# A two-block diffusion transformer on one core: set-up and loads re-laid, the attention's normalising multiplication on GpSimd

### What does this kernel compute?

```python
# 16 sequences, 128 tokens, 256 channels, 16 heads of 16; all float32
m = silu(mod) @ w_ada + b_ada                        # shifts, scales and gates, one row for each sequence
h = _ln(x) * (1 + sc_msa) + sh_msa
x = x + g_msa * (self_attn(h) @ w_so + b_so)         # block S: softmax over 128 keys
h = _ln(x) * (1 + sc_mca) + sh_mca
x = x + g_mca * (topk_cross_attn(h, context) @ w_co + b_co)   # block X: softmax over the 16 largest of 128 scores
h = _ln(x) * (1 + sc_mlp) + sh_mlp
x = x + g_mlp * ((silu(h @ w_m1a) * (h @ w_m1b)) @ w_m2 + b_m2)   # block M, hidden width 1024
q = ada_ln(x, cond, Wss_q); kv = ada_ln(context, cond, Wss_kv)
x = x + softmax(q @ k.T / 4) @ v @ Wp + bp           # block L: cross attention, 16 heads
```

### What was edited?

- The numbers of `DUE` are new for all parts, so every engine's order and the rooms in PSUM are new (five of the rows of the table are shown below). The part `scale` is split in three: `unturn` on VectorE (transposition and reciprocal), `divide` on GpSimd (the multiplication), `scale` on VectorE (second transposition). Each attention has its own tiles for them.
- SyncE asks for five x tiles and three context tiles ahead of the large weights, and the loads stand in another order; the x ring has seven places instead of six. The gates are stored by ScalarE's queue, and the first three gate tiles of S are loaded ahead of the weights of M.
- The bias rows are turned in two transpositions: the 24 rows of `b_ada` and `b_qkv` first, and all 60 later. They and silu(cond) are turned in the score room.
- The 24 transpositions that precede the set-up are replaced by two times 4 products.
- The value operand has 17 columns for each head (16 values and a one) instead of 32, and is not zeroed.

```diff
-Q_COL = {"S": 26, "X": 32, "L": 38}
-K_COL = {"S": 28, "X": 34, "L": 40}
-V_COL = {"S": 30, "X": 36, "L": 42}
+
+SS_COL = 24
+Q_COL = {"S": 18, "X": 32, "L": 38}
+K_COL = {"S": 20, "X": 34, "L": 40}
+V_COL = {"S": 22, "X": 36, "L": 42}
 M1_COL = 44
+NFIRST = 24
 NBIAS = 60
 
 DENSE_BANKS, PROB_PAIRS, LEFT_ROOMS = 4, 2, 3
-WARM_TURNS = 24
-X_RING, CTX_RING, GATE_RING, MASK_RING, GLU_RING = 6, 4, 3, 2, 2
-X_FIRST, CTX_FIRST = 3, 2
+X_RING, CTX_RING, GATE_RING, MASK_RING, GLU_RING = 7, 4, 3, 2, 2
+X_FIRST, CTX_FIRST = 5, 3
...
-    "mods S": (740,),
-    "mods X": (2028,),
-    "stats S": (1212, 1268, 1771, 1827, 2172, 2990, 15797, 20425, 21189, 25272, 28982, 33902, 37584, 43030, 43873, 49023),
-    "score S": (2548, 2985, 4509, 6501, 8701, 11510, 18630, 22418, 24833, 26868, 32202, 35433, 39180, 44335, 45941, 50804),
-    "gated L": (15116, 19824, 20514, 24651, 28334, 33122, 36967, 42429, 43272, 48293, 53767, 56751, 59800, 60877, 61504, 62503),
+    "mods S": (550,),
+    "mods X": (1920,),
+    "stats S": (2340, 2508, 2691, 3083, 3511, 3850, 4319, 19612, 21175, 25487, 31418, 32783, 35519, 41880, 43883, 44329),
+    "score S": (3882, 4275, 6036, 6614, 8814, 9819, 11365, 21599, 24209, 26810, 33076, 34001, 37845, 44297, 44995, 47160),
+    "gated L": (16985, 20544, 24807, 30262, 31669, 34918, 41166, 43162, 43654, 50548, 53211, 56690, 61508, 61860, 62998, 63291),
...
-        v_one = {k: sb(f"v_one_{k}", P, KV_RING[k], H, 32) for k in ATT}
+        v_one = {k: sb(f"v_one_{k}", P, KV_RING[k], H, D + 1) for k in ATT}
...
             sp.dma_start(cond, a["cond_1024"]).then_inc(cond_loaded, 16)
+            load_bias_rows(sp, a["L0_xcond_b_ada"], 0, first_rows_loaded)
             sp.dma_start(w_ada[:, :, 0:2 * C], ada[:, :, 0:2 * C]).then_inc(ada_loaded["S"], 16)
             load_x(sp, 0)
             sp.dma_start(w_qkv[:], chunks(a["L0_xcond_w_qkv"])).then_inc(w_loaded["qkv"], 16)
-            load_ctx(sp, 0)
-            sp.dma_start(ss_kv, chunks(a["L1_xcond_Wss_kv"])).then_inc(ada_loaded["C"], 16)
-            sp.dma_start(w_kv[:], chunks(a["L0_xcond_w_kv"])).then_inc(w_loaded["kv"], 16)
+            load_bias_rows(sp, a["L0_xcond_b_qkv"], 18, first_rows_loaded)
             load_x(sp, 1)
             sp.dma_start(w_ada[:, :, 2 * C:3 * C], ada[:, :, 2 * C:3 * C]).then_inc(ada_loaded["gate"], 16)
             sp.dma_start(w_so[:], chunks(a["L0_xcond_w_so"])).then_inc(w_loaded["so"], 16)
...
             sp.dma_start(gate_bias, gate_chunks.partition_broadcast(B)).then_inc(rows16_loaded, 16)
             for k, v in enumerate((a["L0_xcond_b_so"], a["L0_xcond_b_co"], a["L0_xcond_b_m2"])):
                 sp.dma_start(out_bias[:, k], v.partition_broadcast(B)).then_inc(rows16_loaded, 16)
-            sp.dma_start(w_q[:], chunks(a["L0_xcond_w_q"])).then_inc(w_loaded["q"], 16)
+            load_ctx(sp, 0)
+            sp.dma_start(ss_kv, chunks(a["L1_xcond_Wss_kv"])).then_inc(ada_loaded["C"], 16)
+            sp.dma_start(w_kv[:], chunks(a["L0_xcond_w_kv"])).then_inc(w_loaded["kv"], 16)
+            load_x(sp, 2)
             sp.dma_start(l_kv[:], chunks(a["L1_xcond_Wkv"])).then_inc(w_loaded["lkv"], 16)
             load_ctx(sp, 1)
-            load_x(sp, 2)
+            sp.dma_start(w_q[:], chunks(a["L0_xcond_w_q"])).then_inc(w_loaded["q"], 16)
+            load_x(sp, 3)
             sp.dma_start(w_ada[:, :, 3 * C:6 * C], ada[:, :, 3 * C:6 * C]).then_inc(ada_loaded["X"], 16)
             sp.dma_start(w_co[:], chunks(a["L0_xcond_w_co"])).then_inc(w_loaded["co"], 16)
+            load_ctx(sp, 2)
+            load_x(sp, 4)
+            sp.wait_ge(gates_stored["S"], 16)
+            for n in range(GATE_RING):
+                load_gate(sp, "S", n)
             sp.dma_start(w_ada[:, :, 6 * C:9 * C], ada[:, :, 6 * C:9 * C]).then_inc(ada_loaded["M"], 16)
             sp.dma_start(w_m1[:], chunks(a["L0_xcond_w_m1"])).then_inc(w_loaded["m1"], 16)
             sp.dma_start(w_m2[:], chunks(a["L0_xcond_w_m2"])).then_inc(w_loaded["m2"], 16)
...
+            nc.gpsimd.memset(silu_t[:], 0.0).then_inc(silu_zeroed, 1)
...
-            for k in ATT:
-                for r in range(KV_RING[k]):
-                    nc.gpsimd.memset(v_one[k][:, r], 0.0).then_inc(zeros_step, 1)
-                    if k == "S" and r == 0:
-                        nc.gpsimd.memset(max_parts["S"][:], 0.0).then_inc(zeros_ready, 1)
-            for k in "XL":
-                nc.gpsimd.memset(max_parts[k][:], 0.0).then_inc(zeros_ready, 1)
-            pool.wait_ge(zeros_step, sum(KV_RING[k] for k in ATT))
...
+                if name == "divide":
+                    k = of[0]
+                    if n:
+                        pool.wait_ge(o_t_ready, nth(f"scale {k}", n - 1))
+                    pool.wait_ge(inv_done, nth(f"unturn {k}", n))
+                    for c in range(CK):
+                        e = nc.gpsimd.tensor_tensor(
+                            o_norm[k][:, c].rearrange("p b o e -> p o b e"), o_turned[k][:, 2 * c:2 * c + 2, :, 0:D],
+                            inv[k][:, 2 * c:2 * c + 2].unsqueeze(3).broadcast_to([P, 2, GROUPS, D]), ALU.mult)
+                    e.then_inc(o_normed, 1)
...
+            at = NFIRST
+            for v in (a["L1_xcond_bss_q"], a["L1_xcond_bss_kv"], a["L0_xcond_b_q"], a["L0_xcond_b_kv"],
+                      a["L1_xcond_bq"], a["L1_xcond_bkv"], a["L0_xcond_b_m1"]):
+                at = load_bias_rows(act, v, at, rows_loaded)
...
+                if name == "gate_store":
+                    k = of[0]
+                    act.wait_ge(gate_ready, nth(f"gate_out {k}", 0))
+                    act.dma_start(gates_dram[GATE[k]], gate_rows[:, GATE[k]]).then_inc(gates_stored[k], 16)
...
+            def first_cols():
+
+                dve.wait_ge(setup_turned, 2)
+                nc.vector.tensor_copy(bias_cols[:, 0:NFIRST], score_room[:, P:P + NFIRST]).then_inc(cols_step, 1)
+                dve.wait_ge(cols_step, 1)
+                dve.wait_ge(consts_step, 4)
+                ada = bias_cols[:, 0:18].rearrange("p (k m) -> p k m", m=6)
+                to_ada = mod_bias[:, 0:12].rearrange("p (k m) -> p k m", m=4)
+                nc.vector.tensor_scalar(to_ada[:, :, 0:2], ada[:, :, 2:4], 1.0, None, ALU.add)
+                nc.vector.tensor_copy(to_ada[:, :, 2:4], ada[:, :, 0:2])
+                q_bias_of("S").then_inc(cols_ready, 1)
+
+            def other_cols():
+                dve.wait_ge(setup_turned, 3)
+                nc.vector.tensor_copy(bias_cols[:, NFIRST:NBIAS], score_room[:, 2 * P + NFIRST:2 * P + NBIAS]).then_inc(cols_step, 1)
+                dve.wait_ge(cols_step, 2)
...
+                    if NTH[full, 0] == 0:
+                        first_cols()
+                    if NTH[full, 0] == 1:
+                        other_cols()
...
+                if name == "unturn":
+                    k = of[0]
+                    d = dense_bank[DENSE[f"value {k}", n][0]]
+                    if n:
+                        dve.wait_ge(o_normed, nth(f"divide {k}", n - 1))
+                    dve.wait_ge(value_done, nth(f"value {k}", n))
+                    nc.vector.transpose(o_turned[k][:].rearrange("p j b e -> p (j b e)"), d[:]).then_inc(o_taken, 1)
+                    dve.wait_ge(o_taken, nth(full, n))
+                    nc.vector.reciprocal(inv[k][:].rearrange("p j b -> p (j b)"),
+                                         o_turned[k][:].rearrange("p j b e -> p (j b) e")[:, :, D]).then_inc(inv_done, 1)
                 if name == "scale":
                     k = of[0]
-                    d = dense_bank[DENSE[f"value {k}", n][0]]
-                    dve.wait_ge(value_done, nth(f"value {k}", n))
-                    nc.vector.transpose(o_turned[:].rearrange("p j b e -> p (j b e)"), d[:]).then_inc(o_taken, 1)
-                    dve.wait_ge(o_taken, nth(full, n))
-                    nc.vector.reciprocal(inv[:].rearrange("p j b -> p (j b)"),
-                                         o_turned[:].rearrange("p j b e -> p (j b) e")[:, :, D]).then_inc(inv_done, 1)
-                    dve.wait_ge(inv_done, nth(full, n))
-                    for c in range(CK):
-                        e = nc.vector.tensor_tensor(
-                            o_norm[:, c].rearrange("p b o e -> p o b e"), o_turned[:, 2 * c:2 * c + 2, :, 0:D],
-                            inv[:, 2 * c:2 * c + 2].unsqueeze(3).broadcast_to([P, 2, GROUPS, D]), ALU.mult)
-                    e.then_inc(o_normed, 1)
-                    dve.wait_ge(o_normed, nth(full, n))
+                    dve.wait_ge(o_normed, nth(f"divide {k}", n))
                     if n:
                         dve.wait_ge(out_done, nth(f"out {k}", n - 1))
                     nc.vector.transpose(o_t[:, ATT[k]].rearrange("p c t -> p (c t)"),
-                                        o_norm[:].rearrange("p c b o e -> p (c b o e)")).then_inc(o_t_ready, 1)
+                                        o_norm[k][:].rearrange("p c b o e -> p (c b o e)")).then_inc(o_t_ready, 1)
...
```

(169 more changed lines are left out.)

8 lines of the change are left out of this document (removed), and 222 rows, old and new, of the table DUE.

### Where does the old version spend its time?

One profiled execution on the slowest core, in us unless ns is written; L12 is line 12 of the kernel. 1 busy time (PEld: TensorE's weight loads), 2 busy tenths in 40 slices (PEclk: granted clock), 3 DMA queues, 4 the chain that ended last, 5 costly groups with the idle time before them and its releaser, 6 DMA issues.

```text
span 665.7 us, 20762 instructions
## 1 busy us (share of the span) xinstructions
PE 597.2 (90%) x7672; PEld 510.3 (77%) x7672; DVE 518.5 (78%) x2183; ACT 398.2 (60%) x978; POOL 344.7 (52%) x613
## 2 busy tenths in 40 slices
PE   6689968889999999999998999889999999998984
PEld 4468757778888788787876879778897888797862
DVE  4175989968789597997998898998496899695442
ACT  1246857365685666773854857565766675764641
POOL 4353345363945537546446576427646554746520
PEclk7879999999999999999999999999999999999995
DMA  9950110101010210102002100101100100000000
GB/s 298 380 167 18 33 41 2 35 17 48 19 41 17 58 42 17 58 2 65 10 10 65 33 25 27 42 2 41 57 2 21 30 18 1 27 2 9 3 17 16
DMA packets 19634, 30.27 MB, mean 45 GB/s; under 512 B 1987, under 2 KB 11087, under 8 KB 19279
## 3 DMA queue, kind: packets, MB, share of 16 engines
q1 hardware_dynamic: 19424, 28.93, 14.0%
q10 hardware_dynamic: 111, 0.03, 0.0%
HBM read 26.75 MB, written 2.20 MB: 43 GB/s over the span
## 4 chain that ended last, share of the span: by engine, by line
DVE 51%; PE 27%; issue 7%; POOL 6%; ACT 4%; SPq 3%; DMA 2%; ACTq 0%; POOLq 0%; DVEq 0%
DVE arena L838 10%; DVE arena L850 9%; DVE top L834 7%; DVE next L846 7%; PE dense_bank L1073 4%; PE score_room L997 3%; PE dense_bank L1037 3%; DVE max_parts_S L809 3%; PE dense_bank L1062 3%; DVE max_parts_L L809 3%; PE dense_bank L971 2%; DVE o_turned L856 2%; PE score_room L1012 2%; PE dense_bank L983 2%; DVE ln_stats L799 2%
## 5 line engine op out<-in xcount | busy, mean ns | idle before, releaser
L680 ACT ACTIVATE probs<-score_room 128x1024 f32<-128x1024 f32 x96 | 96.1, 1033 | 63.7 <-PE score_room L1025 36.1
L1073 PE MATMUL dense_bank<-h_t_M,w_m 128*128 128x128 f32 x1024 | 124.2, 277 | 2.4 <-ACT h_t_M L627 2.4
L1073 PEld LDWEIGHTS dense_bank<-h_t_M,w_m 128*128 128x128 f32 x1024 | 118.8, 192 | 5.8 <-issue 3.9
L699 ACT ACTIVATE arena<-dense_bank,bias_cols 128x128 f32<-128x128 f32 x256 | 73.5, 374 | 50.0 <-PE dense_bank L1073 49.8
L576 POOL TENSOR_SCALAR arena<-arena 128x512 bf16<-128x512 f32 x64 | 39.7, 624 | 70.5 <-DVE arena L850 69.5
L850 DVE MATCH_REPLACE8 arena<-next,arena 128x128 f32<-128x128 f32 x256 | 67.7, 276 | 0.0
L838 DVE MATCH_REPLACE8 arena<-top,arena 128x128 f32<-128x128 f32 x256 | 67.7, 276 | 0.0
L567 POOL TENSOR_TENSOR x_in<-x_in,gated 128x256 f32<-128x256 f32 x48 | 34.8, 728 | 55.3 <-DVE gated L884 55.2
L834 DVE MAX8 top<-arena 128x8 f32<-128x128 f32 x256 | 55.0, 277 | 6.3 <-ACT arena L665 6.3
L538 POOL TENSOR_SCALAR ln_cols<-ln_mv 128x1 f32<-128x1 f32 x80 | 15.5, 193 | 83.0 <-DVE ln_mv L801 81.8
L856 DVE STREAM_TRANSPOSE o_turned<-dense_bank 128x512 f32<-128x512 f32 x48 | 33.9, 706 | 27.3 <-PE dense_bank L1037 27.2
(11 more groups left out here) (160 smaller groups left out, 1433.1 us busy)
## 6 DMA issues: line engine op xcount, KB each, us to landing
gates<-gates_dram SPq DMA_DIRECT2D x48, 256.0 KB, 3.3
x_in<-in_x SPq DMA_DIRECT2D x16, 128.0 KB, 2.4
ctx_in<-in_ctx SPq DMA_DIRECT2D x16, 128.0 KB, 3.1
w_m<-in_L_xcond_w_m SPq DMA_DIRECT2D x1, 2048.0 KB, 16.0
out_y<-x_in SPq DMA_DIRECT2D x16, 128.0 KB, 1.7
arena<-in_L_xcond_w_ada SPq DMA_DIRECT2D x2, 768.0 KB, 9.5
w_m<-in_L_xcond_w_m SPq DMA_DIRECT2D x1, 1024.0 KB, 18.4
w_qkv<-in_L_xcond_w_qkv SPq DMA_DIRECT2D x1, 768.0 KB, 5.3
```

What stands on the lines that cost most here:

```text
L680: nc.scalar.activation(probs[:, pair[0], 1024 * u:1024 * u + 1024], score_room[:, 1024 * u:1024 * u + 1024], ACT.Exp).then_inc(probs_ready, 1)
L699: e = nc.scalar.activation(dst[:, P * j:P * j + P], d[:, P * j:P * j + P], ACT.Identity, bias=bias_cols[:, col + j:col + j + 1])
L1073: e = nc.tensor.matmul(d[:, P * j:P * j + P], w_m1[:, c, at:at + P], h_t["M"][:, n % H_RING["M"], c], start=(c == 0), stop=(c == CK - 1))
```

### What were the times without the change?

| what | before |
|---|---|
| time, median of 3 runs | 672.07 us |
| the profiled execution, own time | 667.88 us |
| its span | 665.7 us |
| TensorE matmuls (PE) busy | 597.2 us, 90% |
| VectorE (DVE) busy | 518.5 us, 78% |
| ScalarE (ACT) busy | 398.2 us, 60% |
| GpSimd (POOL) busy | 344.7 us, 52% |
| mean granted TensorE clock | 0.974 of full |

### What did the forecast say?

The kernel was taken as bound by TensorE fed through one fixed order. Sum: 672.1 - 6.3 (x tiles) + 2 (statistics) - 5 (idle time) + 1.5 (handover) = 664.3 us; predicted 665 us, range 654 to 678.

### Faster or slower?

The edit saved 3.6% of the run time.

The changed kernel takes 648.03 us (646.33 to 650.00), the kernel before, run beside it, 672.61 us (668.91 to 675.09): a ratio of 0.964, with a 95% interval of 0.9587 to 0.9693. It is 24.6 us faster, where 7 us were forecast. The profiled execution took 647.68 us, its span 645.7 us. The profiled execution of the kernel before took 667.88 us, 4.7 us less than its median, so the traces show 20.0 of the 24.6 us.

What follows compares the result with a forecast made beforehand.

Steps and rivals of the forecast that it cites:

- 5 of the 42.6 idle us back: TensorE between 50 and 645 us: new order and VectorE's lighter load return 5 of 42.6 us of idle time.
- VectorE's relief: Attention blocks: the multiplication takes 32.3 us from VectorE, which feeds many TensorE waits; counted within the 5 us.
- The start: Before 50 us: five x tiles asked for before the large weights save 6.3 us; later first statistics cost 2 us.
- the wait behind the fourth x tile: Start: VectorE waits 13.30 us for an x tile, holding TensorE 6.29 us; early loading should take 6.3 us away.
- later statistics: Start: first statistics stand behind the third modulation, 6 us later, but tiles then follow without a gap; charged 2 us.
- The first statistics: Start: put near 21 us instead of 14.81 us, behind the third modulation's weights, about 5 MB of loads.
- The handover: Each attention block: GpSimd's multiplication adds two crossings between engines, charged 1.5 us in all.
- The strongest way to slower: Statistics delay everything by their full 6 us; busy GpSimd holds output products 0.2 us in 48 blocks; about 678 us.
- GpSimd's price: Attention multiplication on GpSimd: 0.4 to 0.5 us each for 96, some 43 us more work there.
- 17 value columns instead of 32: Value product in attention: should not become shorter, as its moving side is unchanged.

### Why was the prediction wrong in size and right in direction?

**The main cause is the new order of the parts, by itself and as what makes the move to GpSimd pay.** The kernel went from 672.61 to 648.03 us, while TensorE's busy time stayed at 597.2 and 597.3 us, so only idle time went away (20.0 us of it between the two profiled executions): 1.8 us of it in the first 50 us, 14.6 us from 50 to 610 us, 3.7 us behind that. With everything new but the multiplication left on VectorE, the kernel took 659.63 us, 11.7 us less than the kernel before. With the old order and the multiplication on GpSimd it took 682.69 us, 11.3 us more. The same move is worth 11.6 us in the new order and costs 11.3 us in the old one. With the multiplication on GpSimd in both, the new order with its set-up is worth 34.7 us (682.69 to 648.03). The kernel with the old order had the old start as well, so this figure holds both; what puts the start low is that TensorE's idle time up to 110 us is 21.9 us before and 22.4 us after, and that early tiles gave the old order nothing (below). The clearest mark of the order is TensorE's wait for the turned attention output: 13.0 us before, 22.6 us in the old order with the move, 2.5 us in the new one.

**The step that failed is the term "5 of the 42.6 idle us back".** The prediction counted TensorE's idle time from 50 to 645 us and gave the new order and VectorE's relief together 5 us of it. From 50 us to the end that idle time fell by 18.3 us, from 53.3 to 35.0 us. The term was mis-sized: the prediction set it beside the 32.3 us of work that leaves VectorE and named no wait that would give the 5 us. The waits that fell are those that a fixed list makes: 13.0 to 2.5 us for the turned output, 9.4 to 3.0 us for the normalised tile. Those waits stood in the profile before the change, and a new order can take away any of them.

**The start was wrong, and its error went the other way.** The prediction took 6.3 us off for the wait behind the fourth x tile and put 2 us on for later statistics, 4.3 us in all; the first 50 us gave 1.8 us, and by 110 us nothing of it was left. In the changed kernel TensorE waits 5.07 and 3.72 us for modulation weights instead. The wait does not vanish with the tile. With the x tiles alone asked for early the kernel before took 671.60 us (671.35 us beside it), as VectorE then waited 12.84 us for a context tile. With the context tiles early as well it took 673.30 us (669.92 us beside it), as GpSimd waited 10.98 us for the gate tiles. The changed kernel asks for all three ahead of the large weights; with two x tiles and the first gate tiles put back behind them it takes 652.38 us, 4.4 us more, so in the new order this loading is worth something. The first statistics were put near 21 us and came at 23.68 us.

**VectorE's relief was seen, with too small a price.** In the changed kernel a dead multiplication of the same shape on VectorE, one whose result nobody reads, cost 17.1 us, half of its 33.9 us, though VectorE is busy only 75% of the span; that GpSimd's own multiplications then took 415 to 419 instead of 401 ns is under 2 us of it. A share of busy time doesn't tell the worth of an engine's time where every list is fixed and each wait of one engine is a place in the list of another.

**The handover was charged with 1.5 us in the new order.** No run took it away by itself. The wait that it would lengthen fell by 10.5 us, so it can't be seen there. The strongest way to slower had GpSimd hold the output products by 0.2 us in each of 48 blocks, 9.6 us. That is what the old order showed: with the multiplication on GpSimd this wait grew by 9.6 us, from 13.0 to 22.6 us, at 682.69 us. Whether the handover alone makes these 11.3 us is not shown, as a dead multiplication on GpSimd in the kernel before, for which nobody waits, cost 8.5 us by itself.

**Right were:** GpSimd's price, estimated at 0.4 to 0.5 us each, measured 401 ns for each multiplication (36.6 us busy in all, where 43 us were estimated); and that 17 value columns instead of 32 don't shorten the value product. Its matmuls take 276 to 284 ns before and 274 to 283 ns after, as means of the three attentions.

What stays open is which part of the new order does most, and how much of the 11.7 us without the move is the set-up's: no run has the old set-up and loads with the new order, or the reverse. The medians also differ by 4.6 us more than the two profiled executions, and no trace shows where these are. The new order was also made with the multiplication on GpSimd in it, so one made for VectorE may do better than 659.63 us, and one made for the old loads better than 682.69 us.

### What carries over to other kernels?

Where every engine runs a fixed list, an offload and the order are one change: the same move to an idle engine was worth 11.6 us in one order and cost 11.3 us in another, so plan the order anew for each move before judging it. When pricing a new order, list all the waits of the bounding engine that end at another engine, as what it could take away at most, and don't go by the work that is moved. When a small load stands behind large ones, look at what is next in the same queue before taking its wait as a gain: here it went from x tile to context tile to gate tile, as waits of 13.30, 12.84 and 10.98 us.

### What did the runs show of the hardware?

The multiplication on VectorE reads two tiles in SBUF, and its duration is not steady. Its tile view in the kernel before (duration ns min/median/max, first and last start):

```profile
L862 DVE TENSOR_TENSOR o_norm<-o_turned,inv x96: 276/291/1359, 53.0 to 659.8; 128x128 f32<-128x128 f32 x96
```

and on GpSimd in the changed kernel:

```profile
L597 POOL TENSOR_TENSOR o_norm_L<-o_turned_L,inv_L x32: 397/401/405, 169.9 to 640.3; 128x128 f32<-128x128 f32 x32
```

The median on VectorE is 291 ns, the mean 376 ns and the longest 1359 ns, near the 1275 and 1288 ns of GpSimd's widest multiplications (128x512) in the same kernel. With dead work added on GpSimd the mean rises to 439 ns. On GpSimd it is 397 to 405 ns in the changed kernel, and 415 to 419 ns in the mean with dead multiplications on VectorE beside it. This agrees with the Trainium skill, SBUF — State Buffer, section "SBUF: two separate sides": a VectorE operation with two SBUF inputs and a GpSimd operation that reads SBUF exclude each other for a whole instruction. By that rule the move also saves VectorE's blocked time, which the 376 ns already hold: 96 times 376 less 291 ns is 8.2 us, an estimate.

A stretch in which TensorE stood idle for much of the time was followed by one at a lower granted clock, so the waits were paid for again. The changed kernel, windows of 5 us of PE (window, us, PE busy, PEclk, DMA share, GB/s):

```profile
70.00:75.00 5.00, 1.59 (x37) 1.00 0.21 56
75.00:80.00 5.00, 5.00 (x54) 0.66 0.00 0
80.00:85.00 5.00, 5.00 (x86) 1.00 0.02 5
```

and the kernel before with dead work on GpSimd:

```profile
135.00:140.00 5.00, 2.72 (x43) 0.93 0.23 54
140.00:145.00 5.00, 4.83 (x28) 0.50 0.01 3
```

Busy 2.72 of 5 us, then the lower level (0.50 is 1.2 of 2.4 GHz) for a whole window with 28 matmuls in it. The single waits in these two stretches were short, 1.97 us at the longest in the first and 1.12 us in the second. The kernel before has a mean clock of 1.00 from 50 to 610 us. With the dead work its PE busy time grew from 597.2 to 605.3 us, as the mean clock of the whole run went from 0.974 to 0.962. The Trainium skill, TensorE: Matmul & The Clock Gate, section "HAM oscillation — how this bites in real kernels", has this as its rule for products that come in bursts between waits: the engine falls back to the lower clock in the wait, and the next burst starts slow. Both stretches here agree in this.
